# Scatters ahead of gathers in GpSimd's turn of a woven expert and attention block

### What does this kernel compute?

```python
def _L0_ffn_ref(hidden_tensor, Wr, br, W1, W2, Ws1, Ws2):
    ...
    idx, w = _route(xf, Wr, br)
    gate = jnp.zeros((T, E), w.dtype).at[jnp.arange(T)[:, None], idx].add(w)
    def step(acc, ew):
        w1, w2, g = ew
        h = jnp.square(jax.nn.relu(xf @ w1.T)) @ w2.T
        return (acc + g[:, None] * h, None)
    acc, _ = jax.lax.scan(step, jnp.zeros_like(xf), (W1, W2, gate.T))
    ...
    return shared + moe_out
...
xn = _layernorm(x, axis=-1)
s = _L0_attn_ref(xn, ...)
g = _silu(_L0_ffn_ref(xn, ...))
x = x + s * g
```

### What was edited?

The two indirect-DMA helpers change places in POOL's turn, and the gather goes between the attention's two steps:

```diff
             attend(0, 2)
             attend(0, 3)
             for i in range(n):
-                if i + AHEAD < n:
-                    gather(i + AHEAD)
                 if i:
                     add_results(i - 1)
                 attend(*step(2 * i))
+                if i + AHEAD < n:
+                    gather(i + AHEAD)
                 attend(*step(2 * i + 1))
             add_results(n - 1)
```

### What does the profiler show before the change?

The page is one execution under the profiler, slowest core; times in us unless marked ns, Lnnn a source line. Parts: engine busy times, 40 slices in busy tenths (PEclk is TensorE's granted clock), DMA queues, the critical chain, the costliest instruction groups (busy, mean ns, idle before and its releaser), DMA issues. The chain is left out here.

```text
span 777.6 us, 11674 instructions; the slowest of 8 cores (763.5 to 777.6 us)
## 1 busy us (share of the span) xinstructions
PE 570.2 (73%) x4397; PEld 352.7 (45%) x4397; DVE 466.3 (60%) x770; ACT 352.9 (45%) x506; POOL 320.9 (41%) x238
## 2 busy tenths in 40 slices
PE   0499947798888886987979988820159072878996
PEld 0476423564655645655555655500136041433443
DVE  5575983557555563665636647405869583976433
ACT  1535462854645545464654754503330140125673
POOL 1245357448366574554845746330216630110000
PEclk9799987999999998999989999965559585998999
DMA  7599306398988889889897998553492165010000
GB/s 228 150 294 218 109 1 164 81 223 174 229 187 204 200 195 231 184 168 257 184 221 192 226 239 177 100 68 112 123 366 94 41 74 81 1 56 2 4 2 28
DMA packets 48286, 114.47 MB, mean 147 GB/s; under 512 B 8896, under 2 KB 12608, under 8 KB 43840
## 3 DMA queue, kind: packets, MB, share of 16 engines
q1 hardware_dynamic: 33888, 79.05, 35.7%
q0 software_dynamic: 14336, 34.61, 25.7%
HBM read 90.14 MB, written 22.97 MB: 145 GB/s over the span
## 5 line engine op out<-in xcount | busy, mean ns | idle before, releaser
L744 POOL DMA_INDIRECT sum_scratch<-ex_y,m_places x64 | 112.7, 1760 | 141.2 <-issue 101.8
L733 POOL DMA_INDIRECT ex_xg<-rows_scratch,m_tokens x64 | 84.3, 1318 | 19.7 <-issue 13.8
L885 DVE COPY ex_xT<-bank 128x1024 f16<-128x1024 f16 x32 | 22.1, 692 | 99.5 <-PE bank L1049 99.5
L878 DVE SCALAR_TENSOR_TENSOR ex_wl<-m_ex_stage,ex_wh 128x2048 f16<-128x2048 f32 x32 | 74.0, 2312 | 9.7 <-ACT ex_wh L792 9.7
L60 PE MATMUL bank<-ex_xT,ex_wh 128*128 128x256 f16 x256 | 73.2, 286 | 1.7 <-ACT ex_relu L804 0.9
L61 PE MATMUL bank<-ex_xT,ex_wh 128*128 128x256 f16 x256 | 73.0, 285 | 0.0
L62 PE MATMUL bank<-ex_xT,ex_wl 128*128 128x256 f16 x256 | 73.0, 285 | 0.0
L792 ACT ACTIVATE ex_wh<-m_ex_stage 128x2048 f16<-128x2048 f32 x32 | 60.9, 1904 | 18.3 <-DMA m_ex_stage<-in_WE 14.3
L1049 PE MATMUL bank<-m_ident,ex_xg 128*128 128x128 f16 x512 | 40.9, 225 | 33.1 <-DMA ex_xg<-rows_scratch,m_tokens 21.3
L1832 DVE TENSOR_REDUCE m_mx<-bank 128x1 f32<-128x512 f32 (+2 forms) x96 | 48.1, 552 | 16.1 <-PE bank L1934 12.8
L798 ACT ACTIVATE ex_xT<-bank 128x1024 f16<-128x1024 f16 x32 | 32.6, 1017 | 51.8 <-PE bank L1049 51.8
(11 more groups left out here) (280 smaller groups left out, 1496.0 us busy)
## 6 DMA issues: line engine op xcount, KB each, us to landing
m_ex_stage<-in_WE SPq DMA_DIRECT2D x34, 1024.0 KB, 10.8
m_x<-in_x SPq DMA_DIRECT2D x16, 256.0 KB, 6.6
la_side<-in_w1T SPq DMA_DIRECT2D x16, 256.0 KB, 6.2
la_side<-in_w2T SPq DMA_DIRECT2D x16, 256.0 KB, 6.1
m_stage<-in_w1T SPq DMA_DIRECT2D x4, 1024.0 KB, 15.0
m_stage<-in_w2T SPq DMA_DIRECT2D x4, 1024.0 KB, 16.2
rows_scratch<-ln_xt SPq DMA_DIRECT2D x8, 256.0 KB, 2.3
sum_scratch<-rt_acc SPq DMA_DIRECT2D x1, 2048.0 KB, 8.7
```

The costliest lines, as they stand in the source:

```text
L733: pool.indirect_dma_start(xg[:, t % XR, :], None, m.rows_dram, bass.IndirectOffsetOnAxis(ap=m.tokens[:, t:t + 1], axis=0)).then_inc(gather ...
L744: pool.indirect_dma_start(m.sum_dram, bass.IndirectOffsetOnAxis(ap=m.places[:, at:at + 1], axis=0), y[:, i % 2, half, :], None, compute_op ...
L878: dve.scalar_tensor_tensor(wl[:, i % WR, :], stage[:, i % SR, :], WS, wh[:, i % WR, :], ALU.mult, ALU.subtract).then_inc(w_lo, 1)
```

### How fast was the old version?

| | before |
|---|---|
| median of 3 runs | 774.23 us (773.14 to 799.57) |
| profiled execution, its own time | 779.49 us |
| span of its slowest core (7) | 777.6 us; the cores 763.5 to 777.6 |
| busy: PE, DVE, ACT, POOL | 570.2, 466.3, 352.9, 320.9 us |
| software queue q0, hardware queue q1 (share of 16 DMA engines) | 25.7%, 35.7% |
| woven block, 130 to 470 us: PE busy | 37 to 45 us of each 45 to 51 |

### Did it help?

New time over old: 1.0642, so slower.

The changed kernel takes 825.36 us (median of 4 runs, 821.94 to 841.66) against 773.68 us for the kernel before on the same chip (the runs of the table above and one more): 1.0642 times as long, 95% interval 1.0571 to 1.0712. That is about 50 us more. The ratio leaves out one run of each kernel, of 841.66 and 799.57 us, that fell in a slower state.

The account below looks back on a forecast made before the run. The prediction took the chain of scatters to pace the woven stretch at about 11.8 us per pair. The new loop, free in good turns, cost about 1.8 us in some seven crowded turns, 12 us on the path: 786 us, between 766 and 808.

Parts of the forecast that it names:

- lost lead: On POOL: the gather after a scatter pair now serves one expert earlier, so gathers lose one turn of lead.
- TensorE slips by most of a turn: In the woven stretch: the gather right behind a scatter pair must serve transposes of about that moment, delaying TensorE.
- a loop of scatter, gather, landing, transposes and result: Woven stretch: scatter to gather 3.7 us, landing 7.1, transposes to results 11.6; 22.4 us for two turns, 11.2 per turn.
- the pace of 11.8: Woven stretch before the change: 64 scatter issues from 150.8 to 518.2 us, about 11.8 us per pair.
- some seven turns with landings of about 12 us: Crowded turns, some seven of 32: landing 11.9 us, loop 13.6 us per turn, costing about 1.8 us each.
- The attention's step ahead of the gather: On POOL, in one turn of four: the attention's part comes ahead of the gather; no time was given.
- scatters pace the block: Woven stretch: the chain of scatters, each pair issued only when the one before has landed, sets the pace, not TensorE.
- The strongest way to a faster kernel: POOL, late after the attention's sines: scatters no longer behind two gathers; eight turns, 2 us each, 16 us, to 758 us.

### Why the forecast had the direction and missed the size

The main cause of the measured outcome is the gather's lost lead: POOL issues in program order, and the gather that follows a scatter pair is now for an expert one turn nearer. With the order of the change kept and each gather issued for one expert further, the kernel took 775.39 us, 1.0016 times the kernel before (0.9982 to 1.0049), and TensorE's wait for gathers was 15.2 to 22.2 us over the cores instead of 50.1 to 65.2. The forecast named this cause: TensorE slips by most of a turn, and a loop of scatter, gather, landing, transposes and result closes. It forecast 786 us and at most 808; the kernel took 825.

The step that failed is the price of that loop. The forecast summed it to 11.2 us per turn with the median landing, under the pace of 11.8, and let it cost 1.8 us in some seven turns with landings of about 12 us: 12 us in all. Two terms of the sum stood at nothing.

- The sum ended at the result, and the way from there to the next scatter had no time. With the gather right behind the scatters, and the lead still lost, the kernel took 799.2 us against 775.8: 23 us, where 12 were forecast. As means over turns 1 to 27 and the eight cores, its timelines show 4.1 us from scatter to gather, 7.6 from there to the transposes, 10.0 to the result and 3.1 to the next scatter. That is 24.8 us for two turns, 12.4 per turn, where the forecast had 3.7, 7.1, 11.6 and nothing. Its 11.6 came from a single turn and was too long, which by luck hid half of the missing term. Landings of 12 us, for which it charged, did not occur: on core 0, the slowest, gathers landed in 6.6 us at the median and 9.9 at most (10.9 on the six cores whose traces give landings), and the DMA share from 130 to 500 us was 0.75 to 0.79 over the cores against 0.84 to 0.86 before. What lies behind the missing term is open in part. When POOL's wait for the sines' bias was also taken out from ahead of the scatters, it fell to 2.1 us, but the transposes came later behind their gathers (8.4 us), and the kernel still took 795.0 us against 777.2. How these 18 to 23 us divide between the sines' own work, the landing of the scatter pair before and TensorE was not isolated.
- The attention's step ahead of the gather was named in the forecast and given no time. It is the other half of the loss, or a little more: 825.4 less 799.2 is 26 us (28 by the ratios to the kernel before, 1.0642 and 1.0285), or 3.7 us in each of the seven turns in which POOL has work in that step and a gather behind it. One such turn shows 4.5 us between the scatters' end and the gather, and 3.99 us of TensorE's wait. With the kernel before's order and both steps in between, at the same lost lead, the kernel took 872.7 us.

Three more points. The trace before showed POOL waiting only 2.9 to 8.8 us for VectorE's bias ahead of the sines, which makes that step look cheap. It was so only because POOL ran a turn behind: 10.0 to 11.6 us passed there from a result to its scatter (means of the cores), and 3.6 to 3.8 in the changed kernel, where POOL runs in step with the others and waits 55 to 68 us for the bias. Next, TensorE's waits can be paid a second time in the clock: after one of 3.99 us the granted clock was 0.54, and over the kernel TensorE's busy time on core 5 was 588.2 us instead of 569.1 for the same matmuls, which the sum left out. Last, of the two rows from which the forecast read that scatters pace the block, VectorE's names an earlier scatter's landing, but the scatter's own, at 305.98 us behind 9.26 us of idle time, says `issue` and names no releaser; there the reading was inferred.

The strongest way to a faster kernel, scatters released some 2 us earlier in eight turns, 758 us, did not come about: with the scatters first and the lead kept the time was that of before.

### What carries over to other kernels?

The lead of a prefetch is counted from its place in the order in which its engine issues, not from the number of buffers: moving it behind the other work of its turn takes a turn away, unless its index goes up by one at the same time, and here the six row tiles that were there sufficed for that. Before such a swap, list what that order would put between the event that starts the prefetch and the prefetch itself, waits included, and price each as if it had no slack, since waits that are short in a trace may be so only because that engine runs late. Add the loop up all the way round: here the stretch from a result to the next scatter, 3.1 us, was the one left out.

### What did the runs show of the hardware?

The landing of an indirect gather of 128 rows of 544 f32 numbers (278,528 bytes) varied widely. On core 7 it took 7.1 us at the median and at most 14.0 in the kernel before, at a DMA share of 0.85 from 130 to 500 us, and 6.0 and 10.1 in the changed kernel at 0.74. That the share sets it is not shown: with the gather right behind the scatters and the second attention step moved behind both, the median on core 7 was 7.7 us at 0.79. The Trainium skill, "DMA: Bandwidth & Descriptors", section "Anatomy of one DMA — SWDGE (gpsimd) path", fits 2.0 us plus bytes over 436,000 per us. For this gather that makes an estimate of 2.6 us by that page; the shortest landing of the changed kernel on core 7 is 3.6 us, and the measurement decides.
